# Retrieval layer of a four-layer kernel: one maximum for choosing ten experts, and head probabilities summed in pairs by GpSimd in tiles 0 to 7

**Profiler page.** How to read it: one execution, slowest core, us unless ns; L and a number is a source line. 1 busy time by engine, 2 the same in 40 slices (tenths; PEclk the granted TensorE clock), 3 DMA queues, 4 the chain that set the end, 5 groups by cost and what they waited for, 6 DMA issues and landing times.

```text
span 596.1 us, 8677 instructions
## 1 busy us (share of the span) xinstructions
PE 488.7 (82%) x2827; PEld 398.4 (67%) x2827; DVE 451.4 (76%) x1711; ACT 447.6 (75%) x600; POOL 354.8 (60%) x274
## 2 busy tenths in 40 slices
PE   4248779768899999997998998999998989677575
PEld 2126447546688778777877777887777778566475
DVE  4655867999898998763999978979875984885642
ACT  3215154369899987889789888989999897886891
POOL 3310142287676578176359557696846597599670
PEclk9999899999999999997999999999998989788988
DMA  6100000000000000000000000000000000000000
GB/s 186 46 0 1 18 1 1 0 19 1 2 1 1 2 0 10 1 1 1 1 1 10 1 2 0 12 1 1 10 1 1 2 10 0 1 9 1 0 10 9
DMA packets 8141, 5.56 MB, mean 9 GB/s; under 512 B 1681, under 2 KB 7714, under 8 KB 8098
## 3 DMA queue, kind: packets, MB, share of 16 engines
q1 hardware_dynamic: 8098, 5.03, 2.9%
HBM read 3.98 MB, written 1.05 MB: 8 GB/s over the span
## 4 chain that ended last, share of the span: by engine, by line
DVE 34%; PE 22%; ACT 19%; POOL 12%; issue 11%; DMA 0%; ACTq 0%; POOLq 0%; DVEq 0%
POOL grid L411 6%; ACT grid L543 4%; ACT grid L564 3%; PE ps L1239 3%; DVE cand_rest L799 3%; PE ps L1181 3%; DVE best L779 2%; PE ps L1359 2%; DVE bn L878 2%; DVE top L803 2%; DVE top L794 2%; POOL rstd L434 2%; POOL qs L464 2%; PE ps L1435 2%; PE ps L1211 2%
## 5 line engine op out<-in xcount | busy, mean ns | idle before, releaser
L411 POOL TENSOR_TENSOR grid<-scores 128x1024 f32<-128x1024 f32 x128 | 242.8, 1917 | 37.5 <-PE ps L1239 31.1
L1239 PE MATMUL ps<-ident,grid 128*128 128x128 f32 x1024 | 132.0, 279 | 15.8 <-DVE grid L836 11.7
L1239 PEld LDWEIGHTS ps<-ident,grid 128*128 128x128 f32 x1024 | 119.6, 144 | 27.4 <-DVE grid L836 13.2
L543 ACT ACTIVATE grid<-grid,neg_last 128x1024 f32<-128x1024 f32 x108 | 119.4, 1138 | 1.2 <-DVE last_log L818 1.0
L564 ACT ACTIVATE grid<-grid,last_log 128x1024 f32<-128x1024 f32 x108 | 120.2, 1138 | 0.2
L434 POOL TENSOR_TENSOR rstd<-var_eps,neg_half 128x4 f32<-128x4 f32 (+2 forms) x25 | 28.8, 1152 | 81.0 <-DVE var_eps L886 72.3
L464 POOL TENSOR_TENSOR qs<-qs,rms 128x512 f32<-128x512 f32 x32 | 41.1, 1288 | 25.3 <-ACT rms L676 25.3
L1211 PE MATMUL ps<-w_up,hT 128*128 128x128 f32 x256 | 37.5, 309 | 8.1 <-DVE hT L860 8.1
L1181 PE MATMUL ps<-a3T,w_downT 128*128 128x256 f32 x128 | 37.5, 419 | 6.5 <-ACT gl L511 5.5
L1211 PEld LDWEIGHTS ps<-w_up,hT 128*128 128x128 f32 x256 | 35.9, 223 | 10.2 <-DVE hT L860 9.6
L1403 PE MATMUL ps<-att,v_bd 128*128 128x256 f32 x128 | 37.1, 392 | 6.1 <-DVE att L1087 5.9
(11 more groups left out here) (205 smaller groups left out, 1044.6 us busy)
## 6 DMA issues: line engine op xcount, KB each, us to landing
out<-x SPq DMA_DIRECT2D x8, 128.0 KB, 1.8
xin<-in_L_attn_x SPq DMA_DIRECT2D x3, 256.0 KB, 2.9
qs<-in_L_attn_Wq SPq DMA_DIRECT2D x1, 512.0 KB
qs<-in_L_attn_Wo SPq DMA_DIRECT2D x1, 512.0 KB
w_downT<-in_L_ffn_W_down SPq DMA_DIRECT2D x1, 512.0 KB, 4.6
w_up<-in_L_ffn_W_up SPq DMA_DIRECT2D x1, 512.0 KB, 5.8
xin<-in_L_attn_x SPq DMA_DIRECT2D x2, 128.0 KB, 2.2
w_qkv<-in_L_attn_Wqkv SPq DMA_DIRECT2D x1, 192.0 KB, 2.3
```

The costliest lines, as they stand in the source:

```text
L411: pool.tensor_tensor(grid[:, n % GB, :, :], s[:, 2 * h, :].unsqueeze(2).broadcast_to([P, NS, NS]), s[:, 2 * h + 1, :].unsqueeze(1).broadca ...
L543: nc.scalar.activation(g, g, ACT.Prelu, bias=neg_last[:, k % SLOTS, h:h + 1], alpha=STEEP).then_inc(X["cut_done"], 1)
L1239: last = mm(ps[:, 5 + c // 4, (c % 4) * P:(c % 4 + 1) * P], w[:, c * P:(c + 1) * P], ident[:, :], is_transpose=True, start=(h == 0 and c % ...
```

**Old kernel.**

| | before |
|---|---|
| median of 3 runs | 598.24 us |
| profiled execution, its own time | 598.24 us |
| span of its profile | 596.1 us |
| busy: PE, DVE, ACT, POOL | 488.7, 451.4, 447.6, 354.8 us |
| cuts by ScalarE (L543), 108 of 128 heads | 119.4 us, 1138 ns each |
| small VectorE steps L786, L806, L818, 16 of each | 10.0, 9.9, 9.8 us |
| neg_last (L808), a reduction to 128x8, 16 times | 2.5 us, 155 ns each |
| chain that ended last, by engine | DVE 34%, PE 22%, ACT 19%, POOL 12%, issue 11% |

**Computes.**

```python
q = (x @ Wq + bq).reshape(B, S, 8, 32)            # 8 heads
s1 = einsum('bshd,nd->bshn', q[..., :16], K1)      # 32 scores
s2 = einsum('bshd,nd->bshn', q[..., 16:], K2)      # 32 scores
v1, i1 = top_k(s1, 10); v2, i2 = top_k(s2, 10)
all_scores = v1[..., :, None] + v2[..., None, :]
vals, best = top_k(all_scores.reshape(..., 100), 10)
expert_idx = i1 * 32 + i2 at best
p = softmax(vals)
h = gelu(einsum('bsd,bshkd->bshk', x, W_down[expert_idx])) * p
out = einsum('bshk,bshkd->bsd', h, W_up[expert_idx])
```

**Modification.**

- VectorE chooses with one maximum of eight instead of two with a match-and-replace between them. For that it lowers the leading entries out of the score bank (two compares and one multiply-add), takes the best and second-best sum directly from the lists' heads (five small reductions), and lets the remaining eight come from one MAX8 over 81 candidates.
- The inner 4 x 4 sums, the subtraction of the largest (`top_d`), `last_log` and `log_whole` move from VectorE to GpSimd.
- In tiles 0 to 7, once the probabilities of heads 2 and 3 (and 6 and 7) are done, GpSimd adds the two grids, and TensorE transposes the sum instead of both.
- VectorE masks heads 1, 3, 5, 7 from tile 8 on (32 heads), instead of heads 3 and 7 from tile 6 on (20 heads).
- The TURNS strings are written anew for the new streams, and one wait on the normalisation count (x_normed) is renumbered.

```diff
-FIRST_SHARED = 6
-DVE_HEADS = (3, 7)
+FIRST_SHARED = 8
+DVE_HEADS = 1, 3, 5, 7
...
+SUMMED_TILES = 0, 8
+SUMMED_HEADS = 2, 6
+
+
+def summed(n):
+
+    return SUMMED_TILES[0] <= n // HX < SUMMED_TILES[1] and n % HX in SUMMED_HEADS
+
...
-CHOOSE_STEPS = 8
 LISTS = 2 * HX
+LISTED, CHOSEN = LISTS, LISTS + 8 + HX
+CHOOSE_STEPS = CHOSEN + 1
-NCAND = 2 * NS + INNER * INNER
+NCAND = 2 * NS + INNER * INNER + 1
...
-        cand_rest = sb("cand_rest", [P, HX, NCAND])
-        top = sb("top", [P, 2, HX, 16])
+        leading = sb("leading", [P, 2, HX, 2, NS])
+        cross = sb("cross", [P, HX, 2])
+        top = sb("top", [P, SLOTS, HX, TOPK])
...
+            def choosing():
+                for k in range(TILES):
+                    pairs = best[:, :, :].rearrange("p (h l) n -> p h l n", l=2)
+                    tp = top[:, k % SLOTS, :, :]
+                    yield k, "inner"
+                    pool.wait_ge(X["chosen"], k * CHOOSE_STEPS + LISTED)
+                    pool.tensor_tensor(
+                        cand[:, :, 2 * NS:NCAND - 1].rearrange("p h (i j) -> p h i j", i=INNER),
+                        pairs[:, :, 1, 1:1 + INNER].unsqueeze(3).broadcast_to([P, HX, INNER, INNER]),
+                        pairs[:, :, 0, 1:1 + INNER].unsqueeze(2).broadcast_to([P, HX, INNER, INNER]), ALU.add)\
+                        .then_inc(X["inner_done"], 1)
+                    yield k, "top_d"
+                    pool.wait_ge(X["chosen"], k * CHOOSE_STEPS + CHOSEN)
+                    if k:
+                        pool.wait_ge(X["top_exp"], k)
+                    pool.tensor_tensor(top_d[:, :, :], tp, tp[:, :, 0:1].broadcast_to([P, HX, TOPK]), ALU.subtract)\
+                        .then_inc(X["top_sub"], 1)
+                    yield k, "last_log"
+                    pool.wait_ge(X["top_sub"], k + 1)
+                    pool.wait_ge(X["chosen"], (k + 1) * CHOOSE_STEPS)
+                    pool.wait_ge(X["ln_z"], k + 1)
+                    pool.tensor_tensor(last_log[:, k % SLOTS, :], top_d[:, :, TOPK - 1], log_norm[:, :], ALU.subtract)\
+                        .then_inc(X["last_log"], 1)
+                    if k >= FIRST_SHARED:
+                        pool.wait_ge(X["last_log"], k + 1)
+                        pool.tensor_tensor(log_whole[:, k % SLOTS, :], last_log[:, k % SLOTS, :],
+                                           neg_last[:, k % SLOTS, :], ALU.add).then_inc(X["log_whole"], 1)
+
+            def sums():
+                pairs = [n for n in range(TILES * HX) if summed(n)]
+                for n in pairs:
+                    yield n // HX, f"sum{n % HX}"
+                    pool.wait_ge(X["prob_done"], share(n + 2, False))
+                    a, b = grid[:, n % GB, :, :], grid[:, (n + 1) % GB, :, :]
+                    pool.tensor_tensor(a, a, b, ALU.add).then_inc(X["pair_done"], 1)
+
...
                          M=in_turn(*(mix(u) for u in range(UNITS))),
                          T=in_turn(*(tail(u) for u in range(UNITS))),
...
                 steps.end()
 
             def choosing():
-                st = Steps(dve, X["chosen"], 0, TILES * (LISTS + 3 * HX + 1 + 1))
+                st = Steps(dve, X["chosen"], 0, TILES * CHOOSE_STEPS)
                 did, need = st.did, st.need
 
-                def choose(k, i):
-
+                for k in range(TILES):
                     s = scores[:, k % 2, :, :]
-                    tp = top[:, k % 2, :, :]
+                    in_bank = ps[:, 7, :].rearrange("p (h l n) -> p h l n", h=HX, l=2)
+                    tp = top[:, k % SLOTS, :, :]
                     pairs = best[:, :, :].rearrange("p (h l) n -> p h l n", l=2)
-                    if i == 0:
-                        dve.wait_ge(X["s_sb"], k + 1)
-                        for j in range(LISTS):
-                            did(V.max(best[:, j ^ 1, :], s[:, j, :]))
-                    elif i == 1:
-                        need()
-                        V.tensor_tensor(cand[:, :, 0:2 * NS].rearrange("p h (l n) -> p h l n", l=2),
-                                        ps[:, 7, :].rearrange("p (h l n) -> p h l n", h=HX, l=2),
-                                        pairs[:, :, :, 0:1].broadcast_to([P, HX, 2, NS]),
-                                        ALU.add).then_inc(X["cand_done"], 1)
-                        did(V.tensor_tensor(
-                            cand[:, :, 2 * NS:].rearrange("p h (i j) -> p h i j", i=INNER),
-                            pairs[:, :, 1, 1:1 + INNER].unsqueeze(3).broadcast_to([P, HX, INNER, INNER]),
-                            pairs[:, :, 0, 1:1 + INNER].unsqueeze(2).broadcast_to([P, HX, INNER, INNER]), ALU.add))
-                    elif i == 2:
-                        need()
-                        dve.wait_ge(X["cand_done"], k + 1)
-                        for h in range(HX):
-                            did(V.max(tp[:, h, 0:8], cand[:, h, :]))
-                    elif i == 3:
-                        need()
-                        carry()
-                        for h in range(HX):
-                            did(V.match_replace(cand_rest[:, h, :], tp[:, h, 0:8], cand[:, h, :], LOWEST))
-                    elif i == 4:
-                        need()
-                        for h in range(HX):
-                            did(V.max(tp[:, h, 8:16], cand_rest[:, h, :]))
-                    elif i == 5:
-                        need()
-                        V.tensor_tensor(top_d[:, :, :], tp[:, :, 1:TOPK + 1], tp[:, :, 0:1].broadcast_to([P, HX, TOPK]),
-                                        ALU.subtract).then_inc(X["top_sub"], 1)
-                        did(V.tensor_reduce(neg_last[:, k % SLOTS, :], tp[:, :, TOPK:TOPK + 1], axis=AX.X, op=ALU.max, negate=True))
-                        if k >= FIRST_SHARED:
-                            V.tensor_reduce(last[:, k % SLOTS, :], tp[:, :, TOPK:TOPK + 1], axis=AX.X, op=ALU.max)\
-                                .then_inc(X["lasts"], 1)
-                    elif i == 6:
-                        dve.wait_ge(X["top_exp"], k + 1)
-                        V.tensor_reduce(norm[:, :], top_e[:, :, :], axis=AX.X, op=ALU.add).then_inc(X["z"], 1)
-                    else:
-
-                        dve.wait_ge(X["ln_z"], k + 1)
-                        V.scalar_tensor_tensor(last_log[:, k % SLOTS, :], log_norm[:, :], -1.0, top_d[:, :, TOPK - 1],
-                                               ALU.mult, ALU.add).then_inc(X["last_log"], 1)
-                        if k >= FIRST_SHARED:
-                            V.scalar_tensor_tensor(log_whole[:, k % SLOTS, :], log_norm[:, :], -1.0, tp[:, :, 0],
-                                                   ALU.mult, ALU.subtract).then_inc(X["log_whole"], 1)
-
-                for k in range(TILES):
-                    for i in range(CHOOSE_STEPS):
-                        yield k, f"choose{i}"
-                        choose(k, i)
+                    own = best[:, :, :].rearrange("p (h l) n -> p h (l n)", l=2)
+
+                    def spread(n):
+                        return pairs[:, :, :, n:n + 1].broadcast_to([P, HX, 2, NS])
+
+                    yield k, "lists"
+                    dve.wait_ge(X["s_sb"], k + 1)
+                    for j in range(LISTS):
+                        did(V.max(best[:, j ^ 1, :], s[:, j, :]))
+                    yield k, "leading"
+                    need()
+                    seconds = leading[:, k % 2, :, :, :]
+                    for l in range(2):
+                        did(V.tensor_tensor(seconds[:, :, l, :], in_bank[:, :, l, :],
+                                            pairs[:, :, 1 - l, 1:2].broadcast_to([P, HX, NS]), ALU.is_ge))
+                    yield k, "lowered"
+                    need()
+                    did(V.scalar_tensor_tensor(ps[:, 7, :], seconds.rearrange("p h l n -> p (h l n)"), LOWEST,
+                                               ps[:, 7, :], ALU.mult, ALU.add))
+                    yield k, "cand"
+                    need()
+                    V.tensor_tensor(cand[:, :, 0:2 * NS].rearrange("p h (l n) -> p h l n", l=2), in_bank, spread(0),
+                                    ALU.add).then_inc(X["cand_done"], 1)
+                    yield k, "cross"
+                    for n, out_, start in ((0, tp[:, :, 0], 0), (1, cross[:, :, 0], 1), (2, cross[:, :, 1], 0)):
+                        stride = (8, 7, 9)[n]
+                        did(V.tensor_reduce(out_, own[:, :, start:start + stride + 1:stride], axis=AX.X, op=ALU.add))
+                    need()
+                    did(V.tensor_reduce(tp[:, :, 1], cross[:, :, :], axis=AX.X, op=ALU.max))
+                    did(V.tensor_reduce(cand[:, :, NCAND - 1], cross[:, :, :], axis=AX.X, op=ALU.min))
+                    yield k, "rest"
+                    need()
+                    dve.wait_ge(X["cand_done"], k + 1)
+                    dve.wait_ge(X["inner_done"], k + 1)
+                    for h in range(HX):
```

(62 more changed lines are left out.)

**After the run.** Run time went down by 3.2%.

| | before | after |
|---|---|---|
| median | 598.74 us (598.04 to 599.98) | 579.38 us (578.18 to 580.95) |
| ratio | | 0.9676, 95% interval 0.9644 to 0.9708 |
| span of the profile | 596.1 us | 576.9 us |
| product hT of tiles 0, 7, 15 starts at | 158, 403, 587 us | 185, 407, 569 us |

What follows compares the result with a forecast made beforehand. It took TensorE to bound the early tiles and the chain of choosing, cutting and transposing the later ones; 12 us early plus 10 us later off 598 us gave 576 us, between 559 and 597.

Steps and rivals of the forecast that it cites:

- early term: Tiles 0 to 7, taken as TensorE-limited: of 16.5 us of transpositions saved by pair sums, about 12 us reach the end.
- The sum: Whole kernel: 598 us less 22 us, from 12 us early and 10 us later, gives 576 us.
- the later tiles: Later stage, paced by choosing, cutting and transposing: VectorE's and ScalarE's savings give the end 10 us.
- the three steps that move: Small choosing steps going from VectorE to GpSimd: 29.7 us off VectorE, estimated at 1.5 us a tile on GpSimd.
- GpSimd's 410 us: GpSimd's busy time, whole kernel: 355 becomes 410 us with 31 us of pair sums and 24 us of small steps.
- ScalarE was to lose 13.7 us: ScalarE, whole kernel: 12 cuts of 1.138 us go, 13.7 us less.
- VectorE's 34 us less: VectorE, net: 87 us of choosing goes; 15 us of masks and 38 us of compares, lowering and reductions come.
- The feared hops through GpSimd: Rival: three hops a tile wait behind grid additions, adding 91 us to chains; about 606 us; chance of slower 0.11.

**Why the prediction came out right, with its early term wrong.**

**What caused the gain.** The changed kernel is 19.4 us faster because VectorE and ScalarE do less between one tile's scores and its transpositions (27.7 and 5.7 us less busy in all), in an order of streams that was made for the shorter work; neither the work nor the order brings the gain alone, as the paragraph on the order shows. The pair sums, the part that the change is named for, have no measurable share. Each part undone in the changed kernel shows it. With the choosing of before alone put back the kernel took 641.8 us instead of 579.4 us; with only its four small steps back on VectorE, 613.0 us; with 16 heads masked by VectorE instead of 32, 589.2 us; without the pair sums, 577.9 us.

**The sum.** It gave 12 us to the early, TensorE-limited tiles and 10 us to the later ones, 22 in all and 576 us; 579.4 us was measured. At the product hT of tile 7, VectorE's multiplication that ends a tile's transpositions, the changed kernel was 4 us behind where 12 us ahead were forecast, and after it 21 us were gained where 10 were forecast. The total was near because two errors cancelled, which was luck.

**The failed step: the transpositions in tiles 0 to 7.** The prediction read 57 of 60 us of busy TensorE at full granted clock as a limit, and let 12 of the 16.5 us saved arrive. With TensorE transposing 128 pieces of zeros beside the sums, as much as it was spared, the time rose by 2.3 us; with the sums dropped and all heads transposed, it did not rise at all. Tile 7's product came at 403 us before and 407 us after.

Tiles 0 to 7 did become faster: between their first and last product 245 us passed before and 222 us after. But it was not the sums, for without them it took 220 us; and the first product itself came 27 us later in the new order (158 us before, 185 us after, 186 us without the sums). The stretch before, after, and after without the sums (busy us and instructions of PE, PEld, DVE, ACT, POOL; granted PE clock; DMA):

```profile
158.00:403.00 245.00, 229.25 (x1377) 189.42 (x1378) 202.91 (x761) 214.76 (x292) 162.54 (x117) 0.99 0.01 3
185.00:407.00 222.00, 203.76 (x1184) 164.59 (x1184) 169.50 (x595) 206.69 (x280) 192.33 (x147) 0.98 0.01 3
186.00:406.00 220.00, 210.24 (x1299) 175.55 (x1297) 168.05 (x595) 206.68 (x280) 160.91 (x133) 1.00 0.01 3
```

After the change ScalarE was as full there as TensorE, 206.7 and 203.8 of 222 us, and TensorE did 6.5 us more in a stretch 2 us shorter once the sums were gone. So the transpositions that the sums spare did not set the pace there, however busy TensorE was; the sums alone in the kernel before were not tried. That ScalarE held the early tiles is read from these shares; no run tested it.

**The mis-sized term: the later tiles.** 10 us were given to them; the stretch from tile 7's product to tile 15's shrank from 183 to 162 us. The masks on four heads make up about half: with two heads a tile masked, that stretch took 171 us and the whole kernel 9.8 us more. ScalarE was the busiest engine there, 161 us of 184 before, 142 of 162 after. TensorE's granted clock rose there from 0.93 to 0.96, but that is not the cause: with the old work in the new order it was 0.95, and the stretch took 177 us.

**What the prediction did not see: VectorE's small steps were stalled.** It priced the three steps that move at their busy time, 29.7 us, and asked only what GpSimd would pay. That time was mostly waiting: at their shortest (280, 211 and 146 ns, sixteen times each) the three take 10.2 us. VectorE's and then GpSimd's timeline in the kernel before (start us, us, instruction):

```profile
414.71 0.51 DVE L803 MAX8 top<-cand_rest 128x8 f32<-128x80 f32 x3
415.25 1.26 DVE L806 TENSOR_TENSOR top_d<-top 128x80 f32<-128x80 f32 x1
416.44 0.15 DVE L808 TENSOR_REDUCE neg_last<-top 128x8 f32<-128x8 f32 x1
...
542.15 0.15 DVE L808 TENSOR_REDUCE neg_last<-top 128x8 f32<-128x8 f32 x1
```

```profile
414.50 1.91 POOL L411 TENSOR_TENSOR grid<-scores 128x1024 f32<-128x1024 f32 x1 [0.83 <-PE ps L1239]
416.69 1.91 POOL L411 TENSOR_TENSOR grid<-scores 128x1024 f32<-128x1024 f32 x1 [0.28 <-PE ps L1239]
...
542.10 1.91 POOL L411 TENSOR_TENSOR grid<-scores 128x1024 f32<-128x1024 f32 x1
```

The subtraction to 128x80 starts at 415.25, while GpSimd's grid addition has been running since 414.50, and it ends only 0.1 us after that ends, after 1.26 us; undisturbed it took 0.23 us. The reductions were not held up: the one at 542.15 ran wholly inside a grid addition and took 0.15 us, like the one at 416.44, which ran beside none. On GpSimd the subtraction stands in line with the grid additions; in the changed kernel it took 0.31 to 0.34 us each time. The Trainium skill, "SBUF — State Buffer", section "Who interferes with whom", states that a VectorE instruction with two SBUF inputs contends with a GpSimd instruction that reads SBUF, the later one blocking until the first is done, and that a reduction never does; the trace agrees, 1.26 us against 0.23 us for the subtraction and 0.15 us for both reductions. With the four steps on VectorE again in the changed kernel they took 48.8 us. At their shortest (155, 281, 241 ns sixteen times, 166 ns eight times) they would take 12.2 us, so 36.6 us were waiting; the kernel took 33.7 us more. For the prediction's sum the 29.7 us were the right amount, since they left VectorE either way; what it missed is why the steps pay on GpSimd.

**What it left out: the order.** The change writes the order strings anew, and the prediction gave that no term. The same work (new choosing, 32 masks, no sums) took 613.8 us in the order of before, with the new steps set in by the trace, and 577.9 us in the new one; the old work, with four masks fewer, took 633.2 us in the new order against 598.3 us in its own. Neither order nor work brings the gain alone; of the work in the order of before, the new choosing by itself brought some 2 us (596.7 us). So the costs of undoing a part in the new order (62, 10, 0 us) do not add up to 19.4 us: they hold the price of a misfit too. What each part would bring with an order refitted to it alone was not tried and stays open.

**The other terms.** GpSimd's 410 us came out as 406.9 us, by two errors that cancel: the pair sum took 2.37 us, not 1.92, and the small steps 1.1 us a tile, not 1.5. ScalarE was to lose 13.7 us and lost 5.7 us: 11.1 us of cuts went, and five more loads of activation tables came (1.28 us each). They are the order's: 31 loads in all three kernels in the order of before, 36 in all seven in the new one, whatever the work. VectorE's 34 us less came out as 27.7, again by errors that partly cancel: the match-and-replace and its value load, added up as 27.2 and 10.5 us, ran over each other and took 28.4 us together, and the new compares, lowering and reductions took 32.6 us, not 38. The feared hops through GpSimd did not bite: the Exp behind top_d waited 1.2 us for it in all, where it had waited 12.7 us for VectorE before.

**What to carry to other kernels.**

A busy engine need not be the limit: look whether another is as full in the same stretch, and ask by putting the work back as dummies, which here cost 2.3 us for 128 transposed pieces. Look at the spread of short VectorE steps, not their mean, when GpSimd runs beside them: a 0.2 us addition that sometimes takes 1.9 us marks a step that may be better placed on GpSimd itself, as it was here. In this kernel with its hand-made static orders, the saved work paid only in an order made anew for it, and work tested in a strange order is charged with the misfit (here about 35 us either way).

**What was not expected of the hardware.**

- An elementwise VectorE step with two SBUF inputs took between 0.15 and 1.92 us for 128x8 elements in the kernel before, the long ones ending with a GpSimd operation, mostly a grid addition, that had started ahead of them; reductions of the same size stayed at about 155 ns.
- GpSimd adds two full 128x1024 buffers in 2.37 us, and the same size from two broadcast lists of 32 in 1.92 us. The Trainium skill, "GPSIMD Engine Reference", section "Elementwise — side-by-side cycle accounting", has 4497 ns for 2048 elements, half of which is an estimate of 2.25 us; the full buffers come near it, the broadcast ones are faster.
- 128 transposed pieces, priced at 16.5 us by their group, added 6.6 us to TensorE's busy time when the sums were dropped and 10.5 us as pieces of zeros beside the sums. Why they differ was not tested.
